# A vision tower with three expert loops: column halves, interleaved turns and half rounds

**Profile.** One profiled execution on the slowest core, in us unless ns is written; L12 is line 12 of the kernel. 1 busy time (PEld: TensorE's weight loads), 2 busy tenths in 40 slices (PEclk: granted clock), 3 DMA queues, 4 the chain that ended last, 5 costly groups with the idle time before them and its releaser, 6 DMA issues. The chain is left out here.

```text
span 1495.7 us, 23332 instructions
## 1 busy us (share of the span) xinstructions
PE 1228.0 (82%) x7464; PEld 955.8 (64%) x7464; DVE 674.3 (45%) x1808; ACT 448.3 (30%) x1059; POOL 266.3 (18%) x307
## 2 busy tenths in 40 slices
PE   6847996584499769628999998395887999999998
PEld 5625775274489727518999998053655444479998
DVE  3453663656011255441111111577334643669990
ACT  1313453141133224203233232134033413335530
POOL 1124453133222213140111111411201000000000
PEclk8867998686599958658999999597688999999999
DMA  7622885001589510064878773113002121212221
GB/s 240 202 85 91 243 267 177 1 3 45 175 264 289 182 51 1 1 218 141 270 247 273 268 248 148 43 29 56 3 1 85 57 85 60 74 64 85 70 79 43
DMA packets 85690, 185.51 MB, mean 124 GB/s; under 512 B 17383, under 2 KB 49355, under 8 KB 79342
## 3 DMA queue, kind: packets, MB, share of 16 engines
q1 hardware_dynamic: 78078, 168.42, 35.7%
q0 software_dynamic: 7104, 14.56, 2.8%
q10 hardware_dynamic: 432, 1.57, 0.3%
HBM read 159.29 MB, written 25.21 MB: 123 GB/s over the span
## 5 line engine op out<-in xcount | busy, mean ns | idle before, releaser
L2306 PE MATMUL ps<-kan_basis,kan_w 128*128 128x512 f32 x384 | 166.9, 598 | 8.9 <-DVE kan_basis L2286 8.9
L2314 PEld LDWEIGHTS ps<-kan_w,kan_basis 128*128 128x128 f32 x1024 | 166.4, 190 | 1.1 <-issue 1.1
L2314 PE MATMUL ps<-kan_w,kan_basis 128*128 128x192 f32 x1024 | 166.8, 326 | 0.3 <-DVE kan_basis L2286 0.3
L2286 DVE SCALAR_TENSOR_TENSOR kan_basis<-kan_knot,kan_spline 128x1024 f32<-128x1024 f32 (+1 forms) x112 | 106.9, 989 | 76.3 <-PE ps L2306 72.0
L2306 PEld LDWEIGHTS ps<-kan_basis,kan_w 128*128 128x128 f32 x384 | 73.7, 192 | 101.7 <-issue 101.7
L1435 PE MATMUL ps<-m_h,m2e_w 128*128 128x128 f32 x1152 | 132.4, 276 | 4.3 <-issue 3.8
L1435 PEld LDWEIGHTS ps<-m_h,m2e_w 128*128 128x128 f32 x1152 | 130.5, 192 | 6.7 <-issue 5.9
L1274 DVE COPY m2e_xsT<-ps 128x128 f32<-128x128 f32 x36 | 10.2, 283 | 173.8 <-PE ps L1263 173.8
L1465 ACT ACTIVATE m_h<-ps,m2e_w 128x128 f32<-128x128 f32 x144 | 41.2, 369 | 135.3 <-PE ps L1435 135.3
L1291 POOL DMA_INDIRECT rows_y_out<-m2e_y,m2e_y_at x36 | 34.6, 960 | 234.0 <-DVE m2e_y L1286 228.5
L218 POOL TENSOR_TENSOR n_rstd<-n_var,power 128x1 f32<-128x1 f32 x64 | 38.3, 600 | 209.1 <-DVE n_var L190 209.1
(11 more groups left out here) (498 smaller groups left out, 2308.7 us busy)
## 6 DMA issues: line engine op xcount, KB each, us to landing
m2e_w<-in_e_w SPq DMA_DIRECT2D x36, 1154.0 KB, 7.5
m1e_w<-in_e_w SPq DMA_DIRECT2D x24, 576.0 KB, 5.5
kan_w<-in_kan_w SPq DMA_DIRECT2D x12, 1024.0 KB, 4.9
kan_w<-in_kan_w SPq DMA_DIRECT2D x16, 768.0 KB, 4.2
m0e_w<-in_e_w SPq DMA_DIRECT2D x32, 336.0 KB, 4.1
m0e_w<-in_e_w SPq DMA_DIRECT2D x32, 291.0 KB, 3.8
m1e_w<-in_e_w SPq DMA_DIRECT2D x24, 387.0 KB, 4.6
m2e_w<-in_e_w SPq DMA_DIRECT2D x36, 258.0 KB, 2.7
```

Source lines behind the costliest of these rows:

```text
L2286: dve.scalar_tensor_tensor(basis[:, b % RING, 0:n], knot[:, u, 0:n], ROUND + k, spline[:, u, 0:n], ALU.is_equal, ALU.mult).then_inc(s_basi ...
L2306: mm = pe.matmul(T.ps[:, 4 * half + j, :], w[:, i % WRING, k * HID + j * P:k * HID + (j + 1) * P], basis[:, b % RING, 0:HALF], start=start ...
L2314: mm = pe.matmul(T.ps[:, 4 * half + t, 0:D], basis[:, b % RING, c * HALF + t * P:c * HALF + (t + 1) * P], w[:, i % WRING, (2 * k + c) * D: ...
```

**Starting point.**

| what | value |
| --- | --- |
| median of 3 runs | 1497.73 us (1493.59 to 1498.34) |
| the profiled execution: its own time, its span | 1497.64 us, 1495.7 us |
| PE busy (share of the span) | 1228.0 us (82%) |
| PEld busy (share of the span) | 955.8 us (64%) |
| DVE, ACT, POOL busy (share of the span) | 674.3 (45%), 448.3 (30%), 266.3 us (18%) |
| tiles that the second loop stores (line 1291) | 24, six rounds of four |
| tiles that the third loop stores (line 1291) | 36, nine rounds of four |
| PE busy from 700 to 720 us and from 800 to 820 us (third loop) | 19.96 and 20.00 us of 20.00 |
| DMA share from 800 to 820 us, and from 480 to 500 us (second loop) | 0.83, 0.96 |

**Reference program.**

```python
def _L1_ffn_ref(x, Wr, W1, b1, W2, b2):        # 16 experts, 2 picks, 192 -> 768 -> 192
    probs = jax.nn.softmax(jnp.einsum('bld,ed->ble', x, Wr), axis=-1)
    top_p, top_idx = jax.lax.top_k(probs, 2)
    gating = jnp.sum(jax.nn.one_hot(top_idx, 16) * top_p[..., None], axis=-2)
    def step(y, params):
        W1e, b1e, W2e, b2e, ge = params
        h = jax.nn.gelu(jnp.einsum('bld,df->blf', x, W1e) + b1e, approximate=False)
        out = jnp.einsum('blf,fd->bld', h, W2e) + b2e
        return (y + ge[..., None] * out, None)
    ...

def _L2_ffn_ref(x, gate_w, W1, b1, W2, b2, W3, b3, Wl, bl):   # 32 experts, 2 picks
    scores = jax.nn.softmax(xt @ gate_w.T, axis=-1)
    topk_w, topk_idx = jax.lax.top_k(scores, 2)
    topk_w = topk_w / (topk_w.sum(-1, keepdims=True) + 1e-20)
    h = gelu(jnp.einsum('nd,edh->enh', xt, W1) + b1[:, None, :])     # layer 1: 192 -> 512
    h = gelu(jnp.einsum('enh,ehg->eng', h, W2) + b2[:, None, :])     # layer 2: 512 -> 512
    z = jnp.einsum('eng,egb->enb', h, W3) + b3[:, None, :]           # layer 3: 512 -> 64
    out_all = jnp.einsum('enb,ebo->eno', z, Wl) + bl[:, None, :]     # layer 4: 64 -> 192
    ...
```

**Patch.** There are four parts.

1. Layer 3 of the third loop (64 outputs) writes the even tile's result to partitions 0 to 63 and the odd tile's to partitions 64 to 127, and the products of the two tiles alternate. Layers 3 and 4 become separate steps.
2. In the second and third loop the second turn of a tile (64 numbers of each row) is written as a product with the identity, again with the two tiles in the two halves of the partitions.
3. In the third loop the next pair's turns are put between layer 3 and layer 4, and VectorE adds layer 3's bias before it copies the turned rows.
4. In the second loop a round's second pair of tiles is left out where it holds no rows; the routing counts the first and second pairs that hold rows.

```diff
-        map_f = sb("map_f", [1, m.tiles + 1])
-        round_used = sb("round_used", [1, m.tiles // U])
+        map_f = sb("map_f", [1, m.tiles + 2])
+        round_used = sb("round_used", [1, 2, m.tiles // U])
...
-                chain(dve.tensor_scalar(round_used[:, :], T.consts[0:1, C_IOTA:C_IOTA + m.tiles // U], float(U),
-                                        ends[0:1, E - 1:E], ALU.mult, ALU.is_lt))
-                chain(dve.tensor_reduce(map_f[:, m.tiles:m.tiles + 1], round_used[:, :], AX_X, ALU.add))
+                for pair in range(2):
+                    chain(dve.tensor_scalar(round_used[:, pair, :],
+                                            T.consts[0:1, C_IOTA + 2 * pair:C_IOTA + 2 * pair + m.tiles:U], 1.0,
+                                            ends[0:1, E - 1:E], ALU.mult, ALU.is_lt))
+                chain(dve.tensor_reduce(map_f[:, m.tiles:m.tiles + 2], round_used[:, :, :], AX_X, ALU.add))
...
-    used = eng.value_load(m.expert_of[0:1, m.tiles:m.tiles + 1], min_val=least, max_val=rounds)
+    with_first, with_second = [eng.value_load(m.expert_of[0:1, m.tiles + pair:m.tiles + pair + 1], min_val=least,
+                                              max_val=rounds) for pair in range(2)]
...
+    def empty(i, last_pair):
+        for q in range(last_pair + 1, last_pair + 1 + LAG):
+            turn(i, q, last_pair=last_pair)
+        if at_end:
+            at_end(i + 1, i + last_pair)
+
     for i in range(2):
         for q in range(2):
             turn(i, q, first_pair=-2 * i)
     with eng.Fori(2, rounds) as i:
-        with eng.If(i < used):
-            for q in range(2):
-                turn(i, q)
-        with eng.If(i + 1 == used):
-            for q in range(2, 2 + LAG):
-                turn(i, q, last_pair=1)
-            if at_end:
-                at_end(i + 1)
+        if m.half_rounds:
+            with eng.If(i < with_first):
+                turn(i, 0)
+                with eng.If(i == with_second):
+                    empty(i, 0)
+            with eng.If(i < with_second):
+                turn(i, 1)
+                with eng.If(i + 1 == with_first):
+                    empty(i, 1)
+        else:
+            with eng.If(i < with_first):
+                for q in range(2):
+                    turn(i, q)
+            with eng.If(i + 1 == with_first):
+                empty(i, 1)
...
         def turn_x(pe, at, tiles):
+            if halves:
+                for u in tiles:
+                    pe.wait_ge(s_x[u], 16 * (at.i + 1))
+                    pe.transpose(T.ps[:, 4 * (u % 2), 0:P], x[:, u, 0:P], T.ident)
+                for u in tiles:
+                    pe.matmul(T.ps[half_of(u), 4 * (u % 2), P:2 * P], x[:, u, P:D], T.ident, start=True, stop=True
+                              ).then_inc(s_tp, 1)
+                return
             for u in tiles:
                 pe.wait_ge(s_x[u], 16 * (at.i + 1))
-                if halves:
-                    pe.transpose(T.ps[:, 4 * (u % 2), 0:P], x[:, u, 0:P], T.ident)
-                    pe.transpose(T.ps[0:D - P, 4 * (u % 2), P:2 * P], x[:, u, P:D], T.ident).then_inc(s_tp, 1)
-                    continue
...
-                    dve.tensor_copy(xsT[half_of(u), u, 1, :], T.ps[0:D - P, 4 * (u % 2), P:2 * P]).then_inc(s_xs, 1)
+                    dve.tensor_copy(xsT[half_of(u), u, 1, :], T.ps[half_of(u), 4 * (u % 2), P:2 * P]).then_inc(s_xs, 1)
...
+        def layer3_out(u):
+
+            return T.ps[half_of(u), 4 * (u % 2) + 3, 384:512]
...
-        def layer34(pe, at, tiles):
-            for u in tiles:
-                pe.wait_ge(s_g2, at.after(u, times=FC))
-                if not (at.first and u < 2):
-                    pe.wait_ge(S["s_y"], at.after(u, back=2))
-                for k in range(FC):
-                    mm = pe.matmul(T.ps[0:B, 4 * (u % 2) + 3, 384:512], w23[:, u, W3 + k * B:W3 + (k + 1) * B],
+        def layer3(pe, at, tiles):
+            pe.wait_ge(s_g2, at.after(tiles[-1], times=FC))
+            if not (at.first and tiles[-1] < 2):
+                pe.wait_ge(S["s_y"], at.after(tiles[-1], back=2))
+            for k in range(FC):
+                for u in tiles:
+                    mm = pe.matmul(layer3_out(u), w23[:, u, W3 + k * B:W3 + (k + 1) * B],
                                    h2[:, u, k * P:(k + 1) * P], start=(k == 0), stop=(k == FC - 1))
-                mm.then_inc(s_3, 1)
+                    if k == FC - 1:
+                        mm.then_inc(s_3, 1)
+
+        def layer4(pe, at, tiles):
             for u in tiles:
                 pe.wait_ge(s_z, at.after(u))
...
-        return {"pe": [(2, layer2), (1, layer1), (0, S["turn_x"]), (2, layer34)],
+        return {"pe": [(2, layer2), (1, layer1), (2, layer3), (0, S["turn_x"]), (2, layer4)],
                 "act": [(2, gelu2), (1, gelu1)],
-                "dve": [(0, S["copy_x"]), (2, add_b3), (2, S["copy_y"])],
+                "dve": [(2, add_b3), (0, S["copy_x"]), (2, S["copy_y"])],
...
-        T.m0, T.m1, T.m2 = Moe("m0", "e0_gate", 16, 3, 384, shared=True), Moe("m1", "e1_gate", 16, 2, 768), \
+        T.m0, T.m1, T.m2 = Moe("m0", "e0_gate", 16, 3, 384, shared=True), Moe("m1", "e1_gate", 16, 2, 768, half_rounds=True), \
```

More of the change, by code:

```diff
@@ L839, in __init__ @@
     def __init__(self, name, gate_w, experts, picks, hidden, logit_bank=0, shared=False, renormalise=False,
-                 biased=True):
+                 biased=True, half_rounds=False):
         self.gate_w, self.logit_bank, self.hidden = gate_w, logit_bank, hidden
@@ L844, in __init__ @@
         self.C = picks
+        self.half_rounds = half_rounds
         self.stride = 4 if picks == 3 else 2
@@ L1307, in _, with all_stored @@
             def _(pool):
-                def all_stored(rounds):
+                def all_stored(first_pairs, second_pairs):
                     for u in range(U):
-                        pool.wait_ge(s_out[u], rounds * 16)
+                        pool.wait_ge(s_out[u], (first_pairs if u < 2 else second_pairs) * 16)
                 pipelined(pool, m, steps["pool"], all_stored)
@@ L1471, in add_b3 @@
                 dve.wait_ge(S["s_w"][3][u], S["landed"](3, at.i))
-                dve.tensor_scalar(z[0:B, u, :], T.ps[0:B, 4 * (u % 2) + 3, 384:512], wl[0:B, u, D:D + 1], None,
-                                  ALU.add).then_inc(s_z, 1)
+                dve.tensor_scalar(z[0:B, u, :], layer3_out(u), wl[0:B, u, D:D + 1], None, ALU.add).then_inc(s_z, 1)
         def dve_first(dve):
@@ L2378, in tower @@
             m.row_of = sb(f"{m.name}_row_of", [P, m.tiles], U32)
-            m.expert_of = sb(f"{m.name}_expert_of", [1, m.tiles + 1], I32)
+            m.expert_of = sb(f"{m.name}_expert_of", [1, m.tiles + 2], I32)
         for name in WEIGHTS:
```

**Effect.**

| | before | changed |
| --- | --- | --- |
| median | 1498.03 us (1493.59 to 1498.6, 4 runs) | 1474.14 us (1472.2 to 1476.75, 4 runs) |
| span of the profiled execution | 1495.7 us | 1472.5 us |

What follows compares the result with a forecast made beforehand. The prediction took TensorE to set the third loop's pace, with no waits for transfers. It summed 1497.7 - 17.8 (third loop) - 8.7 (dropped pair) + 2 (branches, routing) = 1473 us, range 1464 to 1488.

Steps and rivals of the forecast that it cites:

- 17.8, 8.7 and 2 us more: Third loop saves 17.8 us over 18 pairs, a dropped second-loop pair 8.7 us; branches, routing and a loaded number cost 2 us.
- Column halves run at the pace of the row halves: Third loop, layer 3: 16 products taking 1.96 us would run at the 1.16 us pace of line 1340's row halves.
- The turns cover the additions: Third loop, behind layer 3: two additions, about 1.1 us, hide turns of some 0.5 us; 3.25 us become about 2.26.
- its slower case: Third loop: halves run serially, each passage into and out stalls 0.90 us; 18 pairs lose 12.8 us, about 1512 us; slower 0.05.
- A pair falls away in the second loop: Second loop: if 22 tiles suffice, one pair, 8.7 us, falls away; somewhat likelier than not; without it about 1482 us.
- the 64-row turns "give next to nothing": Second loop: the 64-row turns were claimed to give next to nothing, with no term in the sum.
- The 2 us for branches and routing: Extra branches, one more routing operation and a second loaded number may cost 2 us.

**Why the sum held, and which step in it failed.**

The main cause of the 23.9 us is the third loop: it became 16.9 us shorter from its first to its last layer 1, because layer 3 of a pair takes 1.09 us in the two column halves instead of 1.96 us one tile after the other, while the next pair's turns fill the time in which VectorE adds the bias. The second cause is one pair of tiles less in the second loop, 8.7 us by its old period.

On the two profiled executions the span fell by 23.2 us. The third loop gave 16.9 us and the second 9.9 us, from first to last layer 1; the parts outside them took 3.6 us more. The prediction had 17.8, 8.7 and 2 us more. So its sum came out close partly because misses of opposite sign cancelled.

Point by point:

- **Column halves run at the pace of the row halves.** The prediction took the 1.16 us of layer 1's row halves for layer 3's 16 matmul instructions; measured were 1.09 us. The Trainium skill, page "TensorEngine Tiling (Array Packing)", section "Theoretical Speedup", has up to a factor of two for a dimension of 64 or less; the trace agrees with 1.96 to 1.09 us, a factor of 1.8.
- **The turns cover the additions.** The prediction expected 2.26 us between layer 1 and the next layer 2 for 3.25 us, 0.99 us less for each pair. Measured were 0.90 us inside a round and 1.12 us at its edge, 1.00 us on average. Inside a round layer 3 is 0.07 us shorter than was taken, and what lies behind it takes 1.26 us instead of about 1.1: turns and additions run side by side, but TensorE also stops three times for 0.17 us, ahead of the turns, between them and ahead of layer 4. The prediction priced such passages only in its slower case, at 0.90 us; it counted one in a pair there, though it spoke of passages into and out of the halves.
- **Neither part does it alone.** With layer 3 at full width and the new order the loop was only 4.9 us shorter than before; with column halves and the old order 6.0 us (230.5 against 236.5); with both 16.9 us. The halves make both tiles end together, so that two additions, 0.73 us, lie behind layer 3: the old order leaves 0.81 us of idle there, and the new order fills it. At full width the first tile's addition already ran beside the second tile's products. Inside a round only 0.21 us of waiting for the second addition was left to fill, and a stop of 0.17 us in the new turns took its place: 3.23 us against 3.25. Nearly all of the 4.9 us lies at the rounds' edges, where the stop at the jump is 0.29 us instead of 0.90. Both kernels keep the new turns; the new order with full width and the old turns was not run.
- **A pair falls away in the second loop.** This was taken as somewhat likelier than not, and so it was: the changed kernel stores 22 tiles instead of 24. With the half rounds alone taken out the second loop took 101.6 us instead of 92.1, 9.5 us for a pair with a period of 9.05 us, so no cost of the branches shows there.
- **The step that failed: the 64-row turns "give next to nothing" in the second loop.** Each tile's second turn, 64 numbers of each row, became a product in column halves, and the prediction put nothing down for it. These turns cost 0.35 us a pair there, 2.8 us over the eight steady intervals of the changed kernel: a pair took 8.70 us before and 9.05 us after, and 8.71 us again when the turns alone were put back. (The whole loop then won only 2.0 us, as layer 1 came to wait for its weights in three of the intervals.) The cause stands in the trace: as a product in column halves between full-width work, the turn brings two stops of 0.17 us, where the old transpositions of 64 columns had none. The Trainium skill, page "TensorEngine Tiling (Array Packing)", section "Key Properties", says that a change of tiling mode drains the engine; the trace agrees only in part: 0.17 us at each passage between full width and column halves, but no stop from the row halves of layer 1 to the column halves of layer 3. The Trainium skill, page "TensorEngine Tiling (Array Packing)", section "Restrictions", also rules out the transpose mode for 32-bit floats in column tiles; no run here shows that.
- **What hid this miss was luck.** The kernel before had one stop of 3.77 us in the second loop that the changed one does not have, somewhat more than the turns cost. The prediction had not reckoned with it. So the second loop's 102.0 us became 92.1: 8.7 us for the pair and 3.8 us for the stop, less 2.8 us given back by the turns, and 0.2 us in the first two intervals (19.9 against 19.7 us).
- **The 2 us for branches and routing** can't be read off. The second loop's first layer 1 stood at 396.65 us before and at 399.39 us after, but it stood at 397.03 and at 402.00 us in the kernels with the old order and with full width, whose code ahead of it is the changed kernel's. Behind the third loop's last layer 1 the six traces differ too, from 577.1 to 584.5 us.

Putting the turns back alone made the kernel no faster: 1474.68 us against 1474.14. The second loop won 2.0 us, and a stop of 3.93 us appeared in the third loop. The stops come when the loop over rounds jumps back for the first time: there the kernel before loses 3.77 us in the second loop, the kernel without half rounds 4.61 us and the one with the old turns 3.93 us in the third, while the changed kernel loses 0.93 us in the third. The traces show where: in the branch of TensorE's own queue that passes over the emptying of the pipeline. It took 4.95, 4.03 and 3.25 us in the three kernels with a long stop, 0.44 us in the changed one, and 0.21 us in the later rounds. It was not the weights: with the old turns those of the first tile of the waiting layer 2 had landed at 720.50 us, and layer 2 began at 726.54 us.

What makes this branch long is open. Loads of instructions are a guess: the trace has five packets on the instruction queues around the stop of 3.93 us (719 to 727 us) and none in a later stretch (745 to 755 us). But the changed kernel has five as well, from 725 to 733 us, around a stop of 0.93 us, and no run took the loads away.

**What to carry to other kernels.**

Two independent products with 64 outputs each can share the array as column halves, but then they end together; look at what waits for both, and put independent work of the engine behind them, or the gain turns into idle: here the third loop lost 10.9 of its 16.9 us when the old order was put back. Where it opens no new wait, put work in column halves next to other work in column halves: each passage to or from full width cost 0.17 us here, more than a transposition of 64 columns took (0.11 us). Where routing sets the number of tiles, half a round left out was worth the full period of its tiles here (9.5 us, with a period of 9.05 us).

**What the runs showed of the hardware that was not expected.**

The stop of 3.93 us cost more than itself. In the kernel with the old turns, these are the stretches around it (busy time and instructions of PE, PEld, DVE, ACT and POOL, the granted TensorE clock, DMA share, GB/s):

```profile
710.00:718.00 8.00, 8.00 (x73) 8.00 (x73) 1.55 (x8) 1.63 (x7) 1.92 (x2) 1.00 0.78 236
718.00:726.50 8.50, 4.91 (x53) 4.00 (x51) 2.40 (x10) 2.95 (x12) 1.68 (x2) 0.99 0.92 319
726.50:735.50 9.00, 8.95 (x66) 8.96 (x67) 0.00 (x0) 1.14 (x4) 0.23 (x1) 0.82 0.89 321
735.50:743.00 7.50, 7.50 (x77) 6.79 (x77) 2.40 (x10) 3.31 (x12) 0.51 (x1) 1.00 0.29 71
```

After the stop the granted clock was 0.82 over the next 9 us, a part of them at 1.2 GHz instead of 2.4, and layer 2's 64 weight loads took 8.73 us instead of 7.22. In the second loop of the kernel before, the granted clock stayed at 1.00 behind the stop of 3.77 us (446 to 455 us).

Between the row halves of layer 1 and the column halves of layer 3 no stop shows (790.11 to 791.20 in the changed kernel), nor between turns and layer 3 when both are in column halves (the kernel with the old order); the 0.17 us come only at passages between full width and column halves.
